# Groups of sums between groups of picks, on TensorE and VectorE, in a two-layer graph network

### What is the reference?

```python
def layer0(h, src, dst, etype):
    msg = h[src] @ W_msg.T + b_msg + edge_embed[etype]
    messages = segment_sum(msg, dst)
    return gru_cell(messages, h)

def layer1(x, row, col):                 # row = src, col = dst
    agg = segment_sum(x[col], row)       # sum x of the target into the source
    h = ((1 + eps) * x + agg) @ W1.T + b1
    h = relu(batch_norm(h))
    return h @ W2.T + b2

x = x + layer0(relu(layernorm(x)), ...)
x = x + layer1(relu(layernorm(x)), ...)
```

### What does the change do?

On PE and DVE the groups of a chunk's sums are dealt out among its pick groups. With n sums to a chunk there are 4n sum groups, and behind each of the four pick groups stand the next n of them. PE gets registers of its own for the sums (`sum_regs`), since the picks' registers now have to last through the chunk. On SP the load of a later chunk's target list (`next_loc`) moves from the head of the chunk to just before the wait for the chunk's last sum. `own_rows` moves behind the loop on DVE; it is called in chunks 0 to 48 alone, where no sums are. Chunks without sums have the same order as before.

```diff
 # SP: feed(j, k, sums, first, own)
-                if not (isinstance(c, int) and c + 2 >= CHUNKS):
-                    sp.wait_ge(S("pick_oh"), (c + 1) * GPC)
-                    loc_in(c + 2, k)
-                for s, h in sums:
+                def next_loc():
+                    if not (isinstance(c, int) and c + 2 >= CHUNKS):
+                        sp.wait_ge(S("pick_oh"), (c + 1) * GPC)
+                        loc_in(c + 2, k)
+
+                if not sums:
+                    next_loc()
+                for i, (s, h) in enumerate(sums):
+                    if i == len(sums) - 1:
+                        next_loc()
...
 # DVE: picks_and_sums(j, k, sums, first, own)
-                layer1_pick(j, k)
-                if own:
-                    own_rows(j * 2 + k, k)
                 offs = []
-                for i, (s, h) in enumerate(sums):
-                    offs.append(group_offsets(s, sumrow, (regs, regs_o)[i % 2]))
-                    for g in range(GPC):
+                for p in range(GPC):
+                    layer1_pick(j, k, p)
+                    for t in range(p * len(sums), (p + 1) * len(sums)):
+                        i, g = t // GPC, t % GPC
+                        s, h = sums[i]
+                        if g == 0:
+                            offs.append(group_offsets(s, sumrow, (regs, regs_o)[i % 2]))
                         sum_keys(s, h, g)
                         if i:
                             sum_add(sums[i - 1][0], g, offs[i - 1])
+                if own:
+                    own_rows(j * 2 + k, k)
                 for g in range(GPC if sums else 0):
                     sum_add(sums[-1][0], g, offs[-1])
...
 # PE: picks_and_sums(j, k, sums, first, own)
                     m.then_inc(S("picked"), 1)
...
-                for s, h in sums:
-                    overlapped_sum(s, h)
+                    for t in range(g * len(sums), (g + 1) * len(sums)):
+                        overlapped_sum(*sums[t // GPC], t % GPC)
+
+            def overlapped_sum(s, h, g):
+
+                if g == 0:
+                    nc.tensor.load(sum_regs, sumrow[0:1, ds(s * CH, CH)])
+                pe.wait_ge(S("key_oh_v"), s * GPC + g + 1)
+                wait(pe, "bank_free", (s - 1) * GPC + g + 1)
+                mm(bank(GPC + g)[:, P:], zeros_b[:, 0:P], zeros_b[:, P:], start=True, stop=True)
```

More of the change, by code:

```diff
@@ L1376, in own_rows, with layer1_pick @@
                 vs.tensor_scalar(Y[:, ds(c * GW, GW)], bank(4 + k)[:, 0:GW], one_eps, None, ALU.mult).then_inc(S("h2_done"), 1)
-            def layer1_pick(j, k):
+            def layer1_pick(j, k, g):
                 c = j * 2 + k
-                dve.wait_ge(S(f"locb_in{k}"), j * 16 + 16)
-                for g in range(GPC):
-                    wait(dve, "picked", c * GPC + g - 3)
-                    vs.tensor_scalar(pick[g], locb[k][:, g * 512:(g + 1) * 512], iota_p, None, ALU.is_equal) \
-                        .then_inc(S("pick_oh"), 1)
+                if g == 0:
+                    dve.wait_ge(S(f"locb_in{k}"), j * 16 + 16)
+                wait(dve, "picked", c * GPC + g - 3)
+                vs.tensor_scalar(pick[g], locb[k][:, g * 512:(g + 1) * 512], iota_p, None, ALU.is_equal) \
+                    .then_inc(S("pick_oh"), 1)
             def sum_keys(s, k, g):
@@ L1581, in _ @@
             slots = [pe.alloc_register(f"step_slot{q}") for q in range(CH)]
+            sum_regs = [pe.alloc_register(f"sum_off{q}") for q in range(CH)]
             def step_offsets(c, row=steprow):
@@ L1591, in wait_tiles, with rel @@
                 pe.wait_ge(S(name), pe.value_load(needrow[:, ds(n, 1)], min_val=1, max_val=TGROUPS))
-            def rel(g, q):
+            def rel(g, q, regs=regs):
                 first = pe.snap(regs[g * G], min_val=0, max_val=(BLOCKS - 1) * P)
@@ L1721, in _, with picks_and_sums @@
             picked_ps = ps[:, 0:GPC, :].rearrange("p a b -> p (a b)")
-            def picks(j, k, own):
+            def picks_and_sums(j, k, sums, first, own):
                 c = j * 2 + k
@@ L1728, in picks @@
                 step_slots(c)
+                if first == 0:
+                    pe.wait_ge(S("h2_done"), TURNS)
                 for g in range(GPC):
@@ L1738, in picks @@
                     m.then_inc(S("picked"), 1)
[L1740 to L1756, removed]
-                for s, h in sums:
-                    overlapped_sum(s, h)
+                    for t in range(g * len(sums), (g + 1) * len(sums)):
+                        overlapped_sum(*sums[t // GPC], t % GPC)
+            def overlapped_sum(s, h, g):
+                if g == 0:
+                    nc.tensor.load(sum_regs, sumrow[0:1, ds(s * CH, CH)])
+                pe.wait_ge(S("key_oh_v"), s * GPC + g + 1)
+                wait(pe, "bank_free", (s - 1) * GPC + g + 1)
+                mm(bank(GPC + g)[:, P:], zeros_b[:, 0:P], zeros_b[:, P:], start=True, stop=True)
+                for q in range(G):
+                    o = bank(GPC + g)[:, 0:P] if q == 0 else ps[:, GPC + g, ds(rel(g, q, sum_regs), P)]
+                    m = mm(o, srows[h][:, g * G + q, 0:F], skeys[g][:, q * P:(q + 1) * P],
+                           start=q == 0, stop=True, skip_group_check=True)
+                m.then_inc(S("sum_done"), 1)
             pe.wait_ge(S("steprow_in"), 96)
```

### Where does the old version spend its time?

How to read it: one execution, slowest core, us unless ns; L and a number is a source line. 1 busy time by engine, 2 the same in 40 slices (tenths; PEclk the granted TensorE clock), 3 DMA queues, 4 the chain that set the end, 5 groups by cost and what they waited for, 6 DMA issues and landing times.

```text
span 4841.8 us, 81761 instructions
## 1 busy us (share of the span) xinstructions
PE 3113.9 (64%) x17495; PEld 2576.4 (53%) x17496; DVE 2694.3 (56%) x4814; ACT 1584.4 (33%) x3268; POOL 3366.1 (70%) x3536
## 2 busy tenths in 40 slices
PE   4577777777777777777944444444446777777757
PEld 3455555555555555555733333333336676666656
DVE  7787777777777777765731111111014655556657
ACT  4433333333333333333442222222222222221246
POOL 1577777777777777774257777777777777777563
PEclk8665555555555555556965555555557888989989
DMA  5333333332332222212222222222224555555565
GB/s 152 97 81 80 81 81 80 80 80 80 81 81 80 68 53 53 53 52 50 79 89 81 81 81 85 81 81 85 81 99 160 198 192 190 188 179 199 184 205 165
DMA packets 316378, 514.30 MB, mean 106 GB/s; under 512 B 73398, under 2 KB 231785, under 8 KB 300237
## 3 DMA queue, kind: packets, MB, share of 16 engines
q1 hardware_dynamic: 209293, 286.59, 18.4%
q0 software_dynamic: 106944, 226.05, 15.7%
HBM read 331.72 MB, written 180.64 MB: 106 GB/s over the span
## 4 chain that ended last, share of the span: by engine, by line
POOL 60%; issue 24%; PE 7%; DVE 3%; DMA 3%; ACT 1%; POOLq 1%; DVEq 0%; SPq 0%; ACTq 0%
POOL sb_ring L672 31%; POOL rows_by_src L702 29%; PE ps L1780 2%; PE ps L1736 2%; DMA sb_stepE<-rows_by_src 2%; PE ps L1749 1%; DVE sb_Y L1401 1%; PE ps L1800 0%; PE ps L1607 0%; PE ps L1792 0%; POOL sb_oh L687 0%; PE ps L1746 0%; DMA rows_by_src<-sb_ring,sb_idxslot 0%; DVE sb_stepE L976 0%; DMA rows_by_src<-sb_cf 0%
## 5 line engine op out<-in xcount | busy, mean ns | idle before, releaser
L702 POOL DMA_INDIRECT rows_by_src<-sb_ring,sb_idxslot x1664 | 1644.2, 988 | 584.5 <-issue 501.5
L672 POOL DMA_INDIRECT sb_ring<-msg_table,sb_idxslot x1664 | 1584.4, 952 | 517.1 <-issue 504.3
L1736 PE MATMUL ps<-sb_H,sb_oh 128*128 x3520 | 774.3, 398 | 849.4 <-ACT ps L877 680.8
L1736 PEld LDWEIGHTS ps<-sb_H,sb_oh 128*128 128x128 f32 x3520 | 687.5, 295 | 941.0 <-issue 940.5
L1607 PE MATMUL ps<-sb_ring,sb_oh 128*128 x3520 | 878.8, 424 | 377.3 <-SPq L480 302.9
L1607 PEld LDWEIGHTS ps<-sb_ring,sb_oh 128*128 128x128 f32 x3520 | 751.7, 310 | 465.3 <-issue 454.6
L1383 DVE TENSOR_SCALAR sb_oh<-sb_oh,sb_cf 128x512 f32<-128x512 bf16 x440 | 205.8, 493 | 1034.9 <-PE ps L1736 1031.5
L801 ACT CAST sb_counts<-ps 54x512 bf16<-54x512 f32 x440 | 255.0, 579 | 1303.5 <-PE ps L1621 1299.3
L883 ACT CAST sb_ring<-sb_skeyE 128x4 f32 (+1 forms) x416 | 82.1, 197 | 1398.0 <-DMA rows_by_src<-sb_ring,sb_idxslot 1389.7
L1240 DVE TENSOR_TENSOR sb_Y<-sb_Y,ps 128x512 f32 x440 | 300.7, 683 | 331.3 <-PE ps L1629 323.8
L1621 PE MATMUL ps<-sb_oh,sb_toh 128*54 128x128 bf16 x1760 | 309.3, 295 | 212.9 <-issue 198.3
(11 more groups left out here) (237 smaller groups left out, 3956.6 us busy)
## 6 DMA issues: line engine op xcount, KB each, us to landing
sb_stepE<-rows_by_src SPq DMA_DIRECT2D x114, 1088.0 KB
sb_oh<-step_targets SPq DMA_DIRECT2D x110, 512.0 KB
rows_by_src<-sb_cf SPq DMA_DIRECT2D x588, 68.0 KB
sb_ring<-msg_table,sb_idxslot POOLq DMA_INDIRECT x1664
rows_by_src<-sb_ring,sb_idxslot POOLq DMA_INDIRECT x1664
sb_ring<-rows_by_src SPq DMA_DIRECT2D x11, 1088.0 KB, 5.2
msg_table<-sb_oh SPq DMA_DIRECT2D x14, 448.0 KB, 3.2
sb_oh<-in_x SPq DMA_DIRECT2D x49, 128.0 KB, 2.1
```

The lines of the kernel that those rows point to most:

```text
L672: pool.indirect_dma_start(out=ring[:, r * G + q, 0:F], out_offset=None, in_=table_d[:, :], in_offset=bass.IndirectOffsetOnAxis(ap=idxslot[ ...
L702: pool.indirect_dma_start(out=rows_d[:, :], out_offset=bass.IndirectOffsetOnAxis(ap=idxslot[:, h, g * G + q:g * G + q + 1], axis=0), in_=r ...
L1736: m = mm(picked_ps[:, ds(slot, P)], pick[g][:, q * P:(q + 1) * P], H[:, ds(off, P)], start=False, stop=True, skip_group_check=True)
```

### How long did it take before?

| | us |
|---|---|
| median of 3 runs (4855.49 to 4863.43) | 4862.93 |
| the profiled execution's own time | 4844.57 |
| its span | 4841.8 |
| POOL busy | 3366.1 (70%) |
| PE busy | 3113.9 (64%) |
| DVE busy | 2694.3 (56%) |
| ACT busy | 1584.4 (33%) |

### What was expected?

POOL's indirect DMAs set the pace, except that with three sums POOL waits 52.3 us for picks. Chunks totalling 305.6 us against 300.4 leave 5 us of wait: gain 47 less 2.5, so 45, 4818 us, range 4803 to 4863.

### What happened to the run time?

Faster: a run takes 0.74% less time than it did.

The changed kernel takes 4827.38 us (median of four runs, 4821.6 to 4829.95) against 4863.18 of the kernel before: ratio 0.9926, 95% interval 0.9913 to 0.9938, so 36 us less. A second comparison gave 0.9931 (0.9917 to 0.9945). The ratios leave out two single runs that lie far above the rest (5436 us with a third buffer, 4951 us of the kernel before); the medians beside them don't. The forecast was 4818 and a gain of 45. The profiled execution after took 4826.3, its span is 4823.9; that of before took 4844.6 and lay 18 us under the usual runs. So the two traces differ by 18 us and the runs by 36, and a part of what follows is where the other 18 are.

The account below looks back on a forecast made before the run.

Parts of the forecast that it names:

- loads: Sign that the forecast is wrong about the row loads: chunks with three sums stay over 25 us.
- The chunk with three sums: Work and gaps on PE for such a chunk after the change sum to 23.0 us, taken as 23.3.
- The head gap: PE's gap at the head of a three-sum chunk stays as it was, 2.3 us.
- the turns: On PE, three turns from sum to pick cost 0.33 us each; from pick to sum in mid-sum, nothing.
- The third sum's rows: Load and one key take 5.9 us under 7.2 us of cover, so hidden with about 1 us to spare.
- Denser DMA: The same bytes in some 305 instead of 353 us make scatters about 0.01 us longer, 2.5 us over 197.
- The rule of the prediction: The 13 chunks may take 300.4 us on PE before POOL waits; beyond that it waits, 5 us forecast.
- Two sums a chunk: POOL sets the pace at 20.0 us a chunk against 18.0 unhindered, so the change is worth nothing there.
- chunk 96: Its third load starts earlier after the change, so it takes about 26 us instead of 34.9.
- the list load: SP's target list, ordered three quarters into a chunk, has 20 us or more to land: cost nothing.
- both slower rivals: Dear turns between picks and sums (4886 us at 3 us a chunk, chance 0.08); PE's clock falls (4931, chance 0.06).
- half the gain: Rival: three-sum chunks take 25 us, POOL still waits 26 us, gain 26, 4837 us; chance 0.16.

Follow-up runs that it names:

- third buffer: Changed kernel with a third buffer for the rows of sums: 0.9909 and 0.9911 of the kernel before; the kernel before in its old order with that buffer: 0.9945.
- three sums alone: Groups dealt out only in chunks with three sums, others as in the kernel before: 0.9953 of it; with the list load moved in all chunks: 0.9955.
- two sums alone: Groups dealt out only in chunks with one or two sums, SP's list too, three-sum chunks as in the kernel before: 4846.84 us, 0.9988 of it.

### Why was the prediction right, and where it was not?

The mechanism holds in part: the gain is there, and most of it is POOL's wait for picks in the three-sum chunks, with PE's shorter chunks as the cause (POOL's wait 52.3 to 16.4; dealt out only there, 23 us). But the forecast had all of its 45 us in that stage, which gave 23 to 25. That the total came within 10 us of it is partly luck: 6 to 12 us came from the two-sum chunks, where nothing was forecast. By two of its own signs the prediction missed: POOL's wait was to fall under 15 us and fell to 16.4, and it called itself wrong (loads) if the three-sum chunks stayed over 25 us, which they did by 0.3.

**The chunk with three sums: 23.3 forecast, 25.3 measured.** This is the term that was mis-sized, 12 x 2.0 = 24 us. PE's waits between the starts of chunks 97 and 109, before:

```profile
PE ps L1736 <- DVE sb_oh L1383: 40.6, 12, 4.1
PE ps L1746 <- DVE sb_Y L1401: 31.6, 22, 2.4
PE ps L1746 <- issue: 8.8, 11, 1.1
PE ps L1736 <- issue: 2.7, 9, 0.3
```

and after:

```profile
PE ps L1748 <- issue: 42.4, 29, 3.7
PE ps L1760 <- DVE sb_Y L1407: 14.3, 12, 1.9
PE ps L1748 <- ACT ps L883: 5.6, 2, 3.1
PE ps L1760 <- issue: 4.0, 6, 1.0
PE ps L1760 <- DVE sb_ranked L1397: 2.4, 3, 1.0
PE ps L1760 <- DVE sb_blk1h L1397: 1.9, 3, 0.8
```

and PE's busy time over the same chunks, before and after:

```profile
4316.00:4634.00 318.00, 233.11 (x1680) 217.48 (x1680) 199.87 (x337) 60.81 (x138) 209.68 (x211) 0.92 0.55 187
```

```profile
4313.00:4616.00 303.00, 232.22 (x1680) 218.29 (x1680) 202.43 (x336) 64.61 (x145) 225.61 (x218) 0.90 0.58 198
```

Per chunk PE is busy 19.4 us and waits 5.9 (before 19.4 and 7.0). The forecast had 17.4 + 0.3 of work and 5.6 of waits. So the waits were nearly right and the work was 1.7 too short: I added groups at their full-speed duration and put the slow level at some tenths, while the row of the clock said 0.92, and 17.4 / 0.90 = 19.3. The comparison that seemed to fit (26.5 less DVE's 3.71) took a wait of DVE for one of PE. What PE waited for DVE's adds, where the late rows reach it, was 31.6 / 12 = 2.6 us a chunk and not 3.7, and 14.3 / 12 = 1.2 are still there.

Inside the waits, two errors nearly cancel. The head gap of 2.3 came from chunk 103 alone; over twelve chunks it was 40.6 / 12 = 3.4, and it is 3.2 now. The starts of sums and the turns were as cheap as I had taken them or cheaper; the 0.68 that I took for a register load was, by its row, a wait for DVE's add. Chunk 102 after, on PE and DVE:

```profile
4441.78 1.56 PE L1748 MATMUL ps<-sb_H,sb_oh 128*128 x8 [3.63 <-issue]
...
4443.87 0.50 PE L1760 MATMUL ps<-sb_zeros_b 128*128 128x384 bf16 x1 [0.53 <-issue]
4444.16 1.82 PE L1763 MATMUL ps<-sb_stepE 128*128 128x128 f32 x8
...
4447.93 1.06 PE L1748 MATMUL ps<-sb_H,sb_oh 128*128 x8
...
4448.82 0.33 PE L1760 MATMUL ps<-sb_zeros_b 128*128 128x384 bf16 x1
...
4453.30 1.15 PE L1748 MATMUL ps<-sb_H,sb_oh 128*128 x8 [0.42 <-issue]
...
4455.61 0.69 DVE L1397 TENSOR_TENSOR sb_stepE<-sb_stepE,sb_cf 128x512 f32<-128x512 f32 x1 [4.24 <-PE ps L1763]
4456.22 0.68 DVE L1407 TENSOR_TENSOR sb_Y<-sb_Y,ps 128x512 f32 x1
...
4457.33 0.32 PE L1760 MATMUL ps<-sb_zeros_b 128*128 128x384 bf16 x1 [0.77 <-DVE sb_Y L1407]
...
4459.07 1.15 PE L1748 MATMUL ps<-sb_H,sb_oh 128*128 x8 [0.53 <-issue]
...
4466.59 2.07 PE L1748 MATMUL ps<-sb_H,sb_oh 128*128 x8 [3.20 <-issue]
```

In this chunk turns from a sum to a pick cost 0 to 0.53 (0.33 forecast), those from a pick to a sum nothing in the middle of a sum, as taken. Behind the head gap the first groups run at the slow level (1.82 for 1.05, with a granted clock of 0.54 from 4444.20 to 4445.90; 2.07 for 1.15, with 0.50 from 4466.60 to 4468.60).

**The third sum's rows: a spare us forecast, 0.8 late.** The load, from the chain of waits in order of time:

```profile
4450.22 5.27 DMA sb_stepE<-rows_by_src
```

It takes what was forecast (5.25). It is ordered 7.1 us before PE starts the third sum's first group, but 0.77 of that is PE's wait for it, so the cover was 6.3 us and not 7.2. What the step left out besides is the add behind the key on DVE: PE's bank comes free only with it, and 5.27 + 0.69 + 0.68 and the turns between make 7.1. So DVE's waits for rows did not nearly vanish, as the prediction said they would (over the twelve chunks 33.3 us in 8 waits, before 45.9 in 12; some of the waits that the profile puts down to PE, as the 4.24 above, end with a load too). The third buffer takes what remained.

**Denser DMA: 2.5 us forecast, 10 measured** (1034 for 996 ns over 260 scatters). The amount was wrong, and by the counts above the cause was too: scatters are held by DVE's keys and one-hots. Over a scatter's usual 0.97 us, those that end 0.80 to 0.88 us behind such an instruction take 16.7 us more in these 260 and took 6.8 before, which is all of the 10. Before, POOL often stood waiting while DVE worked through them; a POOL that waits less meets more of them (44 scatters over 1.1 us, 16 before). The versions with less wait have the slower scatters (1049 ns in the changed kernel with the third buffer, 1065 under the old order), and so each gave back a part of the wait it saved.

**POOL's wait: 5 us forecast, 16.4 measured.** The rule of the prediction took all of the 52.3 us, read from 4290 to 4660, as the stage's own. From chunk 96's first one-hot to chunk 109's it is 46.7 (13.1 after), and POOL then issues 236 scatters and not 197, since it also works off what was in hand. So POOL worked 352.7 - 46.7 = 306.0 us there and not 300.4. The measured chunks, 329.5, leave 23.5 us of wait by the same rule, and scatters slower by 0.041 us take 9.7 of it: 13.8, against 13.1 measured.

**Two sums a chunk: nothing forecast, 6 to 12 us measured.** This step failed. I argued that POOL sets the pace and PE's order therefore can't matter, and took POOL's own pace as given. It isn't: in the old order 6 to 12 scatters of these chunks are held for 1.5 to 2.6 us by DVE's four keys in a row, and the change breaks up that row. The forecast weighed DVE's edit only by what PE waits for. The changed kernel, with none, is 0.9926 and 0.9931 where three sums alone give 0.9953 and 0.9955, so about 12 us; two sums alone gave 6 on a chip where the kernel before was itself faster. The order there is shown to count by these runs; that DVE's part of it does it is read from the counts. The profiled execution of before, from which the forecast was made, showed least of it.

**What held:** chunk 96 at 25.8 (26 forecast), the list load at nothing (1.0004), the turns, and both slower rivals are out: POOL waits 2.1 us in all the two-sum chunks. The clock there is 0.87 after and 0.89 before, but between chunks 66 and 95 it is 0.86 to 0.89 in the traces of the old order and 0.86 to 0.90 in those dealt out, so no fall is shown. The rule that I weighed for that rival (the Trainium skill, "TensorE: Matmul & The Clock Gate", section "A second HAM failure mode: psum-queue depth-cycling": small gaps between groups can make the clock swing) is therefore not seen at work between the two orders here. The rival "half the gain" (25 us a chunk, 4837) described the three-sum chunks better than the forecast did: 25.3 us, and 4833 to 4843 for the kernels that deal out only there.

### What carries over to other kernels?

Take an engine's work per chunk from the stage's window (busy time by number of chunks), not from a good group times a count: the slow groups are in the first and not in the second. Average a gap over all chunks before it becomes a term, and follow a hidden load to the instruction that frees the next engine, not just to the one that reads it. An engine that sets the pace without waiting may still be held from outside: look at its longest instructions, and at what the other engines do just then, before saying that nothing else can help it.

### What did the runs show of the hardware?

POOL's indirect scatter, usually 0.97 us, is held while DVE runs a key or a pick one-hot, and takes up to 3.6 us. Of the 1634 scatters over 1.1 us in the fourteen traces, all find DVE in such an instruction 0.13 us after their start, and 1550 end 0.80 to 0.88 us behind the end of one; of the 7456 that find DVE idle or in an add, none takes over 1.1 us. Both inputs of a key lie in SBUF; an add takes one from PSUM. The Trainium skill ("SBUF — State Buffer", section "Who interferes with whom") states that VectorE and GpSimd share a pair of SBUF ports under an exclusive lock, and that a VectorE instruction with two SBUF inputs contends with a GpSimd one that reads SBUF, one with a single SBUF input outside the two-port modes not. The counts for keys and adds agree with it; the scatter's row names two tiles in SBUF as its inputs. In what mode the one-hots run no trace shows. The same section tells of a probe in which `tensor_tensor` did not stall DMAs, and keys are that instruction: for these indirect DMAs the measurement decides. A row load of SP, which doesn't go through POOL, took as long as before (5.27 and 5.25 us).
